# A graph layer and routed experts on one core: order of the placement, scatter and padding steps around the first expert units

## What was changed

DVE places batch 5 (tiles 20 to 22) ahead of `x2_and_var(24)` and not behind it; POOL scatters tile 20 ahead of `root(24)`. DVE places batch 6 (tiles 23, 24) ahead of the second result of the experts, and PE counts its places ahead of that result too. PE makes the second list of units behind unit 6's first product and the turn of unit 7's rows. The eight pads, which SP issued as three ahead of unit 7's rows and five behind them, are issued as two ahead of unit 6's rows and two ahead of unit 7's on SP, and two each on ACT behind `weigh(1)` and `weigh(2)`.

```diff
@@ SP
-            next_rows(6, row_of(6))
+            row = row_of(6)
+            pad_experts(sp, range(0, 2))
+            next_rows(6, row)
             row = row_of(7)
-            pad_experts(sp, range(0, 3))
+            pad_experts(sp, range(2, 4))
             next_rows(7, row)
-            pad_experts(sp, range(3, NE))
@@ POOL
                 if t == NT - 1:
                     scatter(*to_scatter[t - BATCH - 1])
+                    scatter(*to_scatter[t - BATCH])
                 root(t)
...
-            for t, j in to_scatter[NT - BATCH - 1:FIRST_OF[NB - 1]]:
+            for t, j in to_scatter[NT - BATCH:FIRST_OF[NB - 1]]:
                 scatter(t, j)
@@ DVE
             for t in range(NT):
+                if t == NT - 1:
+                    place(NB - 2)
                 x2_and_var(t)
...
-                if t == NT - 1:
-                    place(NB - 2)
...
             shares(NB - 1)
+            place(NB - 1)
             early_weights(4)
             early_result(1)
-            place(NB - 1)
             early_meta(4)
@@ PE
             for i in range(EARLY):
+                if i == 1:
+                    prefix(NB - 1)
                 result_of(e, i, i % 2)
...
-                if i == 1:
-                    prefix(NB - 1)
+                hidden(i + 2, i % 2)
+                turn_rows((i + 3) % 2, 16 * ((i + 3) // 2 + 1))
                 if i == 4:
                     list_units(spread, bank[0], 2)
-                hidden(i + 2, i % 2)
-                turn_rows((i + 3) % 2, 16 * ((i + 3) // 2 + 1))
@@ ACT
                     weigh(i, i // UNITS, i % UNITS)
+                if 1 <= i <= 2:
+                    pad_experts(act, range(2 * i + 2, 2 * i + 4))
```

## The computation

```python
x = x + gnn(layernorm(x), edges)          # two layers: mean over neighbours @ W_l + x @ W_r + b
tokens = layernorm(x)
probs = softmax(tokens @ router_w.T)
rw, re = top_k(probs, 2)                  # shares normed to a sum of 1
combine = zeros(N, 8).at[n, re].set(rw)
out = tokens
for e in range(8):
    h = gelu(tokens @ w1[e] + b1[e])
    out = out + combine[:, e:e+1] * (h @ w2[e] + b2[e])
return x + out
```

## Where the time went without the edit

| what | before |
|---|---|
| median of the runs | 579.6 us |
| the profiled execution | 583.07 us |
| its span | 581.2 us |
| PE busy | 551.5 us (95%) |
| DVE busy | 366.5 us (63%) |
| ACT busy | 225.1 us (39%) |
| POOL busy | 184.7 us (32%) |
| 470 to 484 us: PE busy, granted clock | 7.04 of 14.00 us, 0.88 |
| 484 to 488 us: PE busy, granted clock | 4.00 of 4.00 us, 0.57 |
| 500 to 560 us: PE busy, granted clock | 60.00 of 60.00 us, 1.00 |

### Its profile

One profiled execution on the slowest core, in us unless ns is written; L12 is line 12 of the kernel. 1 busy time (PEld: TensorE's weight loads), 2 busy tenths in 40 slices (PEclk: granted clock), 3 DMA queues, 4 the chain that ended last, 5 costly groups with the idle time before them and its releaser, 6 DMA issues.

```text
span 581.2 us, 11275 instructions
## 1 busy us (share of the span) xinstructions
PE 551.5 (95%) x3023; PEld 332.8 (57%) x3024; DVE 366.5 (63%) x1259; ACT 225.1 (39%) x426; POOL 184.7 (32%) x180
## 2 busy tenths in 40 slices
PE   4999999999999999999989999999999977999993
PEld 2545555555555555555435555555555866888882
DVE  5988677666666766765335667577888763444441
ACT  4666844444443543544100100000003643556553
POOL 3760000000000000000031033433536785787886
PEclk9999999999999999999999999999999997999998
DMA  8521121011110111111472134775335696868774
GB/s 256 153 83 55 56 65 54 29 55 45 37 55 29 54 49 34 55 36 47 81 243 88 51 111 154 242 219 164 129 97 176 145 260 122 138 106 141 130 121 52
DMA packets 64347, 61.29 MB, mean 105 GB/s; under 512 B 11281, under 2 KB 62334, under 8 KB 64302
## 3 DMA queue, kind: packets, MB, share of 16 engines
q1 hardware_dynamic: 48510, 45.92, 26.5%
q0 software_dynamic: 11200, 14.40, 13.3%
q10 hardware_dynamic: 4592, 0.41, 0.6%
HBM read 32.34 MB, written 29.30 MB: 106 GB/s over the span
## 4 chain that ended last, share of the span: by engine, by line
PE 64%; issue 11%; DMA 11%; POOL 5%; DVE 4%; POOLq 4%; ACT 0%; SPq 0%; DVEq 0%; ACTq 0%
PE bank L1514 23%; PE counts_ps L1514 13%; DMA out<-adj 8%; PE bank L1429 8%; PE counts_ps L751 7%; PE bank L1504 7%; POOLq L695 2%; POOL xs_dram L667 2%; DMA y<-y_dram 2%; PE bank L1419 1%; POOLq L700 1%; PE bank L1674 1%; PE bank L1497 1%; POOL out L707 1%; PE bank L1599 1%
## 5 line engine op out<-in xcount | busy, mean ns | idle before, releaser
L1514 PE MATMUL bank<-y,adj 128*128 128x512 f16 x625 | 154.7, 379 | 0.4 <-ACT zt L1751 0.4
L1514 PE MATMUL counts_ps<-y,adj 128*128 128x512 f16 x625 | 144.3, 379 | 1.9 <-DMA y<-y_dram 1.9
L758 ACT ACTIVATE adj<-counts_ps 128x1000 f32 (+1 forms) x80 | 80.2, 1004 | 58.5 <-PE counts_ps L751 58.5
L1514 PEld LDWEIGHTS counts_ps<-y,adj 128*128 128x128 f16 x625 | 60.5, 101 | 64.6 <-DMA y<-y_dram 4.2
L1514 PEld LDWEIGHTS bank<-y,adj 128*128 128x128 f16 x625 | 57.9, 97 | 59.5 <-issue 13.7
L644 POOL IOTA onehots<- 128x8 int32 x1 | 0.1, 142 | 226.9 <-PE counts_ps L751 226.9
L707 POOL DMA_INDIRECT out<-adj x40 | 64.2, 1604 | 15.3 <-issue 7.5
L1661 PE MATMUL counts_ps<-adj 128*128 128x256 f32 x240 | 57.2, 382 | 0.4 <-ACT adj L1873 0.4
L737 DVE TENSOR_TENSOR onehots<-iota,lo_t 125x1024 f16<-125x1024 f16 x80 | 54.8, 685 | 1.7 <-issue 0.9
L751 PEld LDWEIGHTS counts_ps<-onehots 125*128 125x128 f16 x640 | 42.5, 98 | 23.2 <-ACT adj L758 10.8
L1674 PE MATMUL bank<-adj 128*128 x224 | 54.7, 389 | 0.0
(11 more groups left out here) (292 smaller groups left out, 670.3 us busy)
## 6 DMA issues: line engine op xcount, KB each, us to landing
adj<-xs_dram SPq DMA_DIRECT2D x31, 264.0 KB, 3.2
rows<-z_dram SPq DMA_DIRECT2D x49, 128.0 KB, 2.1
z_dram<-zt SPq DMA_DIRECT2D x33, 128.0 KB, 1.7
adj<-in_L_ffn_w SPq DMA_DIRECT2D x16, 256.0 KB, 3.3
rows<-in_x SPq DMA_DIRECT2D x24, 128.0 KB
out<-yo SPq DMA_DIRECT2D x24, 128.0 KB
y_dram<-yo SPq DMA_DIRECT2D x23, 128.0 KB, 1.7
y<-y_dram SPq DMA_DIRECT2D x4, 640.0 KB, 6.8
```

The costliest lines, as they stand in the source:

```text
L758: nc.scalar.activation(adj[:, :, bass.ds(at, GW * WD)].rearrange("p b (h d) -> p b h d", d=WD), counts_ps[:, 2 * (group % 2):2 * (group % ...
L1514: last = te.matmul(to, adj[:, b, t * P:(t + 1) * P], y[:, b, :], start=(b == 0), stop=(b == NT - 1))
```

## Measured

Run time stayed within half a per cent, down by 0.25%.

The changed kernel takes 580.02 us (median of 20 runs, 577.56 to 581.77) against 581.63 us for the kernel before (median of 20 runs, 578.73 to 583.65). The ratio is 0.9975, 95% interval 0.9963 to 0.9987: the medians are 1.6 us apart, which is less than 1%. Of the first three runs of the kernel before, two (579.55 and 579.6 us) lay at the lower side of its spread, so their median was 2.0 us too low.

What follows compares the result with a forecast made beforehand. PE was taken to set the pace, with stops of 2.50 and 4.70 us. Unit 8's rows asked for 2.9 us sooner plus 2 us of kept clock made about 5 us: 574.6 us, range 571.0 to 579.0.

Steps and rivals of the forecast that it cites:

- the pads were the late condition for unit 8's rows: Before unit 8's rows (loaded at 479.22): SP's last pads land about then; spread and issued earlier, that condition falls away.
- the second list would let unit 8's rows be asked for 2.9 us sooner: PE reaches the list near 474.6, so unit 8's rows are asked for near 476.3 instead of 479.22.
- The sum: On PE up to unit 8: rows asked for 2.9 us sooner, plus another 2 us of clock, about 5 us.
- The two waits that the sum named: On PE before the list: 1.3 us for the later tile 24, 1 us more for batch 6's earlier count.
- the sentence on how the time might end on the other side: Later tile 24 and pads on ACT delay early units' DVE and ACT steps; list 5 us later, time 581 us.
- the early placing has two waits as its price: Placing batch 5 and a POOL scatter delay tile 24, costing PE 1.3 us; batch 6's earlier count costs 1 us.
- the clock would stay up and save about 2 us: Products after the stop at unit 8's rows: a shorter stop keeps most of the clock, saving another 2 us.
- POOL would follow: POOL idled 3.36 and 2.47 us at units 5 and 6, so it can follow; 5.8 us together caps the gain.

Runs made afterwards that it cites:

- pads and early placing: The changed kernel with only the second list of units put back ahead of unit 6's product: 578.69 us against 581.62 before, ratio 0.9946.

## Afterwards

### Why the prediction missed

The forecast was 574.6 us (range 571.0 to 579.0), 5.0 us below the 579.6 us that stood for the kernel before. The change gained 1.6 us, and the kernel before, in 20 runs, takes 581.63 us: 574.6 + 3.4 us of gain that did not come + 2.0 us by which the first three runs were low = 580.0 us. The 2.0 us lie within the spread of the runs; the 3.4 us are the forecast's own miss.

**The main cause of the small gain.** The spread and earlier pads are worth 4.3 us: with them alone the kernel took 577.29 us against 581.62 (ratio 0.992). The earlier placing of batches 5 and 6 costs PE more than half of that again. With the pads and the later list, but all placing as before, it took 577.59 us (ratio 0.9912, interval 0.9885 to 0.994), and with the early placing added, which is the changed kernel, 580.02 us (0.9975, 0.9963 to 0.9987). Put in without the pads, the new order makes the kernel slower: 583.43 us (1.0033). The dearer part seems to be the one at tile 24 (batch 5 placed and tile 20 scattered early): undone alone, it brings the ratio to 0.9919, while undoing batch 6's brings 0.9952; their intervals overlap by 0.001.

**That the pads were the late condition for unit 8's rows: right.** Before, SP's last wait ahead of these rows was 2.5 us for a pad to land, and PE stood 4.70 us. In the kernel with only the pads spread, PE's stop there is gone. The Trainium skill, "DMA: Bandwidth & Descriptors", section "Issuing engines are not separate DMA queues", says that DMAs issued from several engines run on the same 16 DMA engines, and that concurrent issue saves only the sequencer's time. What the trace shows of this is the sequencer's time: SP's last five pads took 6.04 us to issue, and in the changed kernel the pads were issued two by two, in 1.78 and 2.14 us on SP and 1.75 and 2.38 us on ACT. No run here tells how much of the gain is due to the earlier start and how much to issuing from a second engine.

**That the second list would let unit 8's rows be asked for 2.9 us sooner: wrong, and this is the step that failed.** Counted from PE's first turn of expert rows, they were asked for after 33.2 us, against 33.1 us before. The sum put PE 2.3 us late when it has finished unit 4's second product, the last work that the list followed before. By then it was 4.3 us late (27.97 us after the first turn against 23.65). The two waits that the sum named are real but larger than it put them. At tile 24 PE idled 1.01 and 0.59 us and lost 2.1 us by the turn of unit 3's rows (1.3 forecast). At the count of batch 6 it idled 1.66 us and lost another 2.1 us, start to start (1 forecast). The sum also treated the two stops as independent. They are not: DVE sat idle for 2.04 us until POOL, busy with the scatter of tile 20, gave the power for tile 24, and everything after on DVE, the choice of batch 6 included, moved back. With tile 24 put on time the stop at the count fell to 0.95 us.

**A term the sum left out: ScalarE.** The pads on ACT stood only in the sentence on how the time might end on the other side, with no share in the sum. ACT's timeline in the changed kernel (a trailing q marks its own DMA issues):

```profile
469.21 2.38 ACTq L438 DMA_DIRECT2D xs_dram<-biases  x2
472.84 0.84 ACT L1881 ACTIVATE adj<-counts_ps,onehots 128x256 f32<-128x256 f32 x2 [3.13 <-issue]
473.57 0.60 ACT L1875 ACTIVATE adj<-counts_ps 128x512 f32<-128x512 f32 x1
```

ACT computed nothing for 3.13 us around the issue of two pads, and PE stood 1.12 us for the copy in the third line, just ahead of unit 6's first product, behind which the list now waits. The kernel that has the same new order, but the pads in their old places on SP, shows neither: ACT starts the same activations 1.9 us sooner after the first turn, and PE has no stop at that product:

```profile
470.85 0.84 ACT L1880 ACTIVATE adj<-counts_ps,onehots 128x256 f32<-128x256 f32 x2 [1.78 <-PE counts_ps L1662]
```

```profile
472.72 1.89 PE L1662 MATMUL counts_ps<-adj 128*128 128x256 f32 x8
```

So the spread pads bring this stop. That it is their issue on ACT, and not the pads moved within SP, is argued from the rows above; no run took it alone. The two excesses, 2.0 us of waits and 1.1 us at this product, make the list late: it was made 31.3 us after the first turn, where the forecast (474.6, or 28.5 us after it) lay 2.8 us sooner. That is nearly all of the 2.9 us by which unit 8's rows should have come sooner.

**That the early placing has two waits as its price: seen, but with no gain to set against it.** The forecast named the waits and still took the placing for part of a change that pays. If it was to pay, then by earlier adds on POOL. The third add starts 22.3 us after the first turn in the changed kernel and 21.9 us before, so nothing came of it there.

**That the clock would stay up and save about 2 us: right.** Before, eight second products behind the 4.70 us stop took 3.62 us, and 1.89 us once the granted clock was back at 1.00; in 484 to 488 us it was 0.57, which lies between the 1.2 and 2.4 GHz levels. In the changed kernel, behind a stop of 1.26 us, they took 1.89 us, and the granted clock in the same window was 1.00. The Trainium skill, "TensorE: Matmul & The Clock Gate", section "What's actually happening", tells of just these two states, with the lower one after idle time; the trace agrees, by 3.62 against 1.89 us.

This is also nearly all that the changed kernel won. Its stop ahead of unit 8's rows is 3.4 us shorter, but 3.0 us of that only say that PE arrived there 3.0 us later (35.1 us after the first turn against 32.1). It turned the rows 36.3 us after the first turn, against 36.8 before: 0.5 us won. The turn and the eight products behind it ran at full clock: 2.2 us won. Together these are the 2.7 us by which the turn of unit 9's rows came sooner in the two traces (40.28 and 42.95 us after the first turn).

**That POOL would follow: right, as far as the runs go.** With the pads alone, where PE was furthest ahead (5.8 us at the turn of unit 9's rows), the adds of units 4 to 7 ran with 0.30 us between them, and the time still fell by 4.3 us. From there to its last add POOL was never idle for more than 1.32 us at a time in that kernel, so how much further PE could be ahead before POOL sets the time is not shown.

### What to carry to other kernels

When one of several conditions of a wait is moved earlier, find by how much the next one lies behind it, and keep that one still: here the pads were worth 4.3 us alone, and 1.6 us together with moves that delayed the list. A stop that gets shorter is no gain by itself: ask whether its end came sooner or its start came later. Here 3.0 of 3.4 us were a later start. Small work that was moved ahead of a norm and a count which the busiest engine waits for was paid at once by that engine, 4.3 us in all; such a move can pay only if what it feeds was late. Undoing the parts one at a time costs little and finds the part of a change to be dropped.

### What was not expected of the hardware

- Issuing a DMA can take time from ScalarE's activations. The pads are 264 KB each, and two of them took 1.75 us and the next two 2.38 us to issue on ACT, about 1 us a pad. ACT showed no activation in the 3.13 us around the second pair; 1.25 us of this lie behind the end of the issue, and no row says what they were spent on. The first pair fell into a time in which ACT waited for PE, and cost nothing that the rows show.
- The slow products behind a stop differed with it: eight took 3.62 us behind a stop of 4.70 us and 2.79 us behind one of 3.51 us, in the kernel with all but the pads. Behind the stop of 2.50 us at the list PE stayed at full clock: the next eight products took 1.97 us.
- Stretches that no edit touches vary by more than the change is worth. From the turn of unit 9's rows to the end of the span it was 92.1 us before, 90.2 us after, 92.2 us with the pads alone and 90.6 us with pads and early placing. PE's own work there is steady, 81.7 to 82.1 us to its last turn in all eight kernels; what varies is the stretch behind that turn, 8.3 to 10.6 us, in which POOL's last adds run. One execution of each kernel cannot tell whether that is chance. One pair of profiles would have credited the change with 5.5 us.
